# GNN stack on one core: TensorE's wait for gathered rows, per round of four visits or per visit

## The diff under test

`grp_row` (group number of each visit) becomes `landed_row` (group number plus one). In both stages TensorE loads this number for every visit and waits for that group, in place of one load and one wait per four visits. The four slot numbers are still loaded once per round.

```diff
-                    v.tensor_copy(grp_row[:, :], ps_grp[:, :])
+                    v.tensor_scalar(landed_row[:, :], ps_grp[:, :], 1.0, None, ALU.add)
...
-        def group_of(eng, v):
-            return eng.value_load(grp_row[0:1, bass.ds(v, 1)], min_val=0, max_val=GROUPS - 1)
+        def groups_for(eng, v):
+            return eng.value_load(landed_row[0:1, bass.ds(v, 1)], min_val=1, max_val=GROUPS)
...
                                 if k == 0:
-                                    newest = group_of(pe, v + RING - 1)
                                     slots = several(mybir.EngineType.PE, slot_row[0:1, bass.ds(v, RING)], SLOTS - 1)
-                                    pe.wait_ge(s_landed, newest + 1)
+                                pe.wait_ge(s_landed, groups_for(pe, v))
                                 pe.wait_ge(s_oh, v + 1)
                                 pe.wait_ge(s_acc, v + 1)
...
                         def numbers(n):
-                            newest = group_of(pe, n + RING - 1)
-                            slots = several(mybir.EngineType.PE, slot_row[0:1, bass.ds(n, RING)], SLOTS - 1)
-                            pe.wait_ge(s_landed, newest + 1)
-                            return slots
+                            return several(mybir.EngineType.PE, slot_row[0:1, bass.ds(n, RING)], SLOTS - 1)
 
                         def body(n, k, slots):
+                            pe.wait_ge(s_landed, groups_for(pe, n))
                             pe.wait_ge(s_oh, n + 1)
                             pe.wait_ge(s_acc, n + 1)
```

More of the change, by code:

```diff
@@ L132, in build @@
         blk_row = sb(top, "blk_row", [1, VP], I32)
-        grp_row = sb(top, "grp_row", [1, VP], I32)
+        landed_row = sb(top, "landed_row", [1, VP], I32)
         src_g = sb(top, "src_g", [P, TILES], I32)
```

## The computation

```python
# GCN
xw = x @ W
msgs = xw[row] * norm[:, None]
out = segment_sum(msgs, col, num_segments=n)
# GGN
h = x @ W_in.T + b_in
m = h @ W_msg
agg = segment_sum(m[src], dst, num_segments=n_nodes)
...
dst = minimum((6250 * uniform(...) ** 2.0).astype(int32), 49999)   # many edges at low nodes
_o = argsort(dst, stable=True)
```

## Baseline

| | |
|---|---|
| timed runs | 5886.26, 5888.56, 5888.63 us |
| span of the profiled execution | 6933.2 us |
| PE busy | 3719.0 us (54%) |
| DVE busy | 3593.0 us (52%) |
| POOL busy | 3988.6 us (58%) |
| GCN edge sums, first to last matmul | from 2696.8 to 3866.5 us |
| GGN edge sums, first to last matmul | from 5751.8 to 6833.3 us |

### Profiler output for the unedited kernel

The page is one execution under the profiler, slowest core; times in us unless marked ns, Lnnn a source line. Parts: engine busy times, 40 slices in busy tenths (PEclk is TensorE's granted clock), DMA queues, the critical chain, the costliest instruction groups (busy, mean ns, idle before and its releaser), DMA issues. The chain is left out here.

```text
span 6933.2 us, 103287 instructions
## 1 busy us (share of the span) xinstructions
PE 3719.0 (54%) x29332; PEld 3188.5 (46%) x29332; DVE 3593.0 (52%) x11040; ACT 1531.5 (22%) x3908; POOL 3988.6 (58%) x4360
## 2 busy tenths in 40 slices
PE   3555466555434452434454588888885853333436
PEld 1444355544333442334444477777774742223334
DVE  3278655587723343333344577777778951122225
ACT  0255200255300002000000244444442130000003
POOL 6366666266666645666666366666661455666662
PEclk8655577855566676555555799999997976566568
DMA  5266433366522223555564255555553731111111
GB/s 159 88 195 197 141 107 109 95 194 195 165 71 74 73 68 89 137 145 150 157 164 128 72 174 174 175 173 176 174 175 96 205 87 40 47 45 46 45 45 33
DMA packets 511394, 846.13 MB, mean 122 GB/s; under 512 B 116566, under 2 KB 220655, under 8 KB 510271
## 3 DMA queue, kind: packets, MB, share of 16 engines
q0 software_dynamic: 140576, 316.92, 17.7%
q1 hardware_dynamic: 210451, 305.33, 14.5%
q10 hardware_dynamic: 159840, 217.27, 10.8%
HBM read 654.62 MB, written 186.50 MB: 121 GB/s over the span
## 5 line engine op out<-in xcount | busy, mean ns | idle before, releaser
L2456 POOL DMA_INDIRECT s_rows<-rel_tab,src_v x832 | 786.6, 945 | 489.9 <-remote 280.7
L265 POOL DMA_INDIRECT stash<-gat_tab,src_g x784 | 750.9, 958 | 424.3 <-issue 167.4
L265 POOL DMA_INDIRECT gcn_rows<-gcn_tab,src_g x784 | 754.6, 963 | 416.2 <-issue 227.1
L265 POOL DMA_INDIRECT ggn_rows<-ggn_tab,src_g x784 | 744.2, 949 | 413.7 <-issue 224.8
L1621 PE MATMUL e_psb<-tmp,e_oh 128*128 x3328 | 639.7, 362 | 602.0 <-DVE e_oh L1589 391.1
L265 POOL DMA_INDIRECT stash<-in_x,src_g x732 | 705.8, 964 | 385.3 <-issue 154.6
L1621 PEld LDWEIGHTS e_psb<-tmp,e_oh 128*128 128x128 f32 x3328 | 575.2, 262 | 666.9 <-issue 666.4
L1954 PE MATMUL ggn_pso<-ggn_rows,ggn_oh 128*128 x1952 | 389.0, 374 | 693.1 <-issue 273.0
L1169 PE MATMUL g_psc<-g_parts,g_oh 128*128 128x52 bf16 x9408 | 480.5, 222 | 479.5 <-DVE g_oh L1088 260.7
L1954 PEld LDWEIGHTS ggn_pso<-ggn_rows,ggn_oh 128*128 128x128 f32 x1952 | 351.8, 274 | 731.0 <-issue 729.3
L1169 PEld LDWEIGHTS g_psc<-g_parts,g_oh 128*128 128x128 bf16 x9408 | 426.3, 120 | 534.3 <-DVE g_oh L1088 294.6
(11 more groups left out here) (507 smaller groups left out, 8609.8 us busy)
## 6 DMA issues: line engine op xcount, KB each, us to landing
g_lo_rows<-lo_rows ACTq DMA_DIRECT2D x392, 256.0 KB
oh_dram<-tmp ACTq DMA_DIRECT2D x208, 256.0 KB
s_oh<-oh_dram SPq DMA_DIRECT2D x208, 256.0 KB
edge_v<-acc SPq DMA_DIRECT2D x208, 256.0 KB
r_values<-edge_v SPq DMA_DIRECT2D x208, 256.0 KB, 2.9
edge_v<-stash SPq DMA_DIRECT2D x205, 256.0 KB
e_values<-edge_v SPq DMA_DIRECT2D x205, 256.0 KB
tmp<-drel_rows ACTq DMA_DIRECT2D x208, 128.0 KB
```

What stands on the lines that cost most here:

```text
L265: pool.indirect_dma_start(rows[:, t, :], None, tab[:, :], bass.IndirectOffsetOnAxis(ap=edges[:, t:t + 1], axis=0)).then_inc(s_land, 16)
L2456: pool.indirect_dma_start(rows[:, n % RING, t, :], None, rel_tab[:, :], bass.IndirectOffsetOnAxis(ap=src_v[:, n * GT + t:n * GT + t + 1], ...
```

## On the chip

Run time stayed within half a per cent, down by 0.17%.

The changed kernel takes 5876.71 us (median of 20 runs, 5871.84 to 5880.86) where the kernel before takes 5887.18 us in the same comparison (20 runs, 5875.62 to 5891.28). The ratio is 0.9983, 95% interval 0.9977 to 0.9989: faster by 0.17%, about 10 us, between 6.5 and 13.5 us.

The account below looks back on a forecast made before the run. The prediction took GpSimd's issue of gathers to bound both edge-sum stages. About 3 us saved at each stage's end, 6 us in all, with nothing from the middle and little load cost, took 5888.56 us to 5882 us, range 5852 to 5908 us.

Parts of the forecast that it names:

- the place it named: End of each stage: only one or two visits need the last group, not four; 6 us saved in all.
- both stages are bound by the issue of gathers: GCN and GGN edge sums: 784 gathers on GpSimd want about 980 us, 244 visits about 325 us.
- the 152.6 us that GpSimd waited in the first trace: GpSimd's wait for something labelled a DMA; most of it taken as added by the profiled execution, spanning 6933.2 us.
- The saving at the ends: End of each stage: 5.3 us of visits before, 1.3 to 2.6 us afterwards; about 3 us saved per stage.
- Starting earlier in the middle gives nothing: Middle of both stages: no gain, as fourteen slots cover the lag and GpSimd goes on issuing.
- The cost of the added register loads: TensorE in both stages: two loads and a wait cost some 0.14 us, and TensorE has room for it.
- The rival, in which visits set the pace: Both stages: 183 added loads each show at up to 0.12 us, 44 us, 5932 us; slower by over 0.2%: 0.20.

## Review

### Why the prediction was right, and where it was off

**The main cause: three visits of four no longer stand behind the last gather.** With the old wait the last four visits of each stage all started once the last group had landed, and from that start to the last addition it took 7.37 us in the GCN and 6.86 us in the GGN stage. With the new wait only the last visit is left there, 2.58 and 2.57 us. The two ends give 9.1 us, of which nearly 3 us are lost again in the last stage (below); the measured gain is 10.5 us (6.5 to 13.5). With the new wait in the last round alone the kernel was 9.1 us faster than before (3.5 to 14); with four more visits per stage held back it was 11 us slower (5 to 15).

**The forecast of 5882 us, 0.1% down and most likely within 0.2%, held:** 5876.71 us, down by 0.17%, from the place it named. That the change stayed within 0.2% owes something to luck: the interval, 0.11% to 0.23%, reaches over that line, the ends gave 9 us where 6 were forecast, and a loss that the prediction didn't name took back nearly 3 us.

**That both stages are bound by the issue of gathers was right.** The prediction put 784 gathers at 980 us and read the 152.6 us that GpSimd waited in the first trace as something that the profiled execution had added. In the changed kernel the GGN gathers run from 4783.1 to 5763.6 us, 980.5 us, and GpSimd's longest wait in the stage is 0.3 us; the kernel before, traced again with a span near its time, is the same in this.

**The saving at the ends was mis-sized, 3 us per stage where 4.3 and 4.8 us were measured.** The prediction priced visits at 1.3 us, from a stretch where twenty of them ran one after another, and left one or two of them for the end. Only one was left in each stage. The price itself is right for a visit added to a running burst: with eight visits held back in place of four, the ends grew by 5.3 and 5.5 us. It leaves out the start, as TensorE comes to the real end out of a wait. Four visits from a standing start took 6.9 to 7.4 us, not 5.3 us, and the last visit of the changed kernel took 2.57 us, of which 2.07 us are its matmuls and the rest its addition and the gap before it, not 1.3 us. In the GGN stage of the changed kernel the same eight matmul records last 2.07 us at a granted clock of 0.50 (1.2 GHz), after a wait of 5.44 us, and 1.15 us at 1.00 (2.4 GHz), in the visit before, which follows a pair of visits by 1.11 us. The Trainium skill, "TensorE: Matmul & The Clock Gate", section "What's actually happening", says that the array runs at 1.2 GHz when idle and at 2.4 GHz when busy. The trace agrees: it has both levels within these two visits.

**"Starting earlier in the middle gives nothing" is neither borne out nor refuted; it is a matter of 4 us at most in the traces.** With the new wait everywhere but in the last round the kernel was 6.0 us faster than before (0.6 to 11 us), although its ends were the old ones. But a kernel that also loads a number at every visit and waits for the round's newest group, as before, was already 4.3 us faster (10 us faster to 0.6 us slower), and the two lie only 1.7 us apart. In the traces the gathers of the first took 986.1 and 979.2 us, those of the second 987.4 and 981.7 us, and those of the changed kernel 985.5 and 980.5 us. That is 3 to 4 us in the two stages, of which some may be the traces' own: in the GAT stage, which the change leaves alone, the same traces differ by 1.1 us in the same direction. Waits for slots don't account for it: in the GGN stage GpSimd waited for TensorE for 3.7 us in all with the old rule and 0.3 us with the new one, each time for the 0.3 us that a gap takes anyway. The gathers themselves were a little longer with the old rule, 949 ns against 947 ns on average in the GGN stage, and the longest 1.42 us against 1.05 us. That the bursts of four visits slow a gather that runs beside them is a guess; no run separates it. Nor does any run explain the 4.3 us of the kernel with the added loads and the old rule, if they are more than noise; so part of the 10.5 us may come with the changed program and not with its waiting rule.

**The cost of the added register loads was rightly put at next to nothing.** A kernel with a load and a wait at every visit but the old condition came to a ratio of 0.9992 (0.9983 to 1.0001). The rival, in which visits set the pace and loads cost up to 44 us, is ruled out: in the changed kernel TensorE waits 505.9 us for announcements in the GGN stage alone.

**Something is given back that the prediction didn't name.** From the last GGN matmul to the end of the kernel it is 102.6 us in the changed kernel (5769.5 to 5872.1) and 101.7 us with the new wait in the last round only, but 99.4 to 100.0 us in the kernel before and in the three variants that end on a burst of visits (the new wait everywhere but in the last round, the added loads with the old rule, eight visits held back). After one visit TensorE enters the last stage at the lower clock, granted 0.50 over its first 4.7 us; after a burst the clock is 1.00 there. Its first matmul pairs last 1.92 us and 1.02 us. From the first matmul of that stage to the first of its second block it is 7.37 us in the changed kernel and 4.76 us in the kernel before, and these 2.6 us are nearly the whole loss. The rows, changed kernel first:

```profile
5771.86 1.09 PE L2254 MATMUL gru_psa<-ident,acc 128*128 128x128 f32 x4 [1.97 <-PEq L118]
...
5772.74 1.92 PE L2262 MATMUL gru_psr<-tmp,w_hhT 128*128 128x512 f32 x2
...
5779.23 0.60 PE L2254 MATMUL gru_psa<-ident,acc 128*128 128x128 f32 x4
```

```profile
5795.88 0.63 PE L2257 MATMUL gru_psa<-ident,acc 128*128 128x128 f32 x4 [1.48 <-PEq L118]
...
5796.34 1.02 PE L2265 MATMUL gru_psr<-tmp,w_hhT 128*128 128x512 f32 x2
...
5800.64 0.60 PE L2257 MATMUL gru_psa<-ident,acc 128*128 128x128 f32 x4
```

The sum by the traces is then 9.1 from the ends, 3 to 4 from the gathers, less about 3 given back: 9 to 10 us, beside the 10.5 us measured. The first and the last term are read straight off the rows; the middle one isn't shown to come from the change.

### What to carry to other kernels

Where one engine's stream of gathers sets the pace of a stage and the consumer has time to spare, a coarser or finer wait is worth what it leaves behind the last landing, and in this kernel little, if anything, in the middle; count the work that stands there, and price it at the clock of an engine that has just waited. Look at the stage behind it too, since it may now start at the lower clock. If only the end matters, the finer wait in the last round alone gets nearly all of it. And when a trace spans much more than the timed runs, check its waits against the plain sum of the instructions before building on them.

### What the hardware showed that was not expected

- The same kernel was traced with a span of 6933.2 us and of 5894.1 us. In the longer one VectorE's additions waited 660.6 us in the GGN stage for something labelled a DMA and TensorE fell twenty visits behind; in the shorter one VectorE waits for TensorE alone, and TensorE for announcements.
- The finer wait lowers TensorE's granted clock: 0.67 of full speed over the GGN sums before, 0.56 after. The windows view of the kernel before, then of the changed one (stretch, its length, busy us and instructions of PE, PEld, DVE, ACT and POOL, granted clock, DMA share, GB/s; PEld is TensorE's loading of weights):

```profile
4830.00:5794.00 964.00, 377.24 (x1947) 355.06 (x1946) 271.73 (x1224) 0.00 (x0) 723.44 (x759) 0.67 0.20 52
```

```profile
4814.00:5770.00 956.00, 448.62 (x1950) 397.29 (x1948) 275.59 (x1224) 0.00 (x0) 719.21 (x760) 0.56 0.20 53
```

  The same matmuls are busy for 448.6 us in place of 377.2 us, with no cost that shows while TensorE waits for gathers. The 3 us that the last stage loses come from the visits just ahead of it and not from this mean: with the new wait in the last round alone the granted clock over the GGN sums is 0.67, as before, and the last stage still takes 101.7 us.
